# A decoder on one core: the ffn's weights loaded in an earlier stage and quantised in parts, x and the first attention's weights loaded in one block

**Profiler page.** How to read it: one execution, slowest core, us unless ns; L and a number is a source line. 1 busy time by engine, 2 the same in 40 slices (tenths; PEclk the granted TensorE clock), 3 DMA queues, 4 the chain that set the end, 5 groups by cost and what they waited for, 6 DMA issues and landing times. The chain is left out here.

```text
span 3242.8 us, 85996 instructions
## 1 busy us (share of the span) xinstructions
PE 2653.5 (82%) x33006; PEld 1936.8 (60%) x33006; DVE 2034.8 (63%) x3734; ACT 1574.7 (49%) x2946; POOL 1358.5 (42%) x1483
## 2 busy tenths in 40 slices
PE   1888888888858888867677779999999999996565
PEld 1667777777732222224466667888888888885333
DVE  4888888888857888848577743434334343434676
ACT  2555555555527777731233314344443434442565
POOL 1888888888832333314222212222222222220665
PEclk9899999999978999979799989999999999998576
DMA  3000000000013333300000020000000000000000
GB/s 119 2 1 0 0 0 0 0 0 0 0 36 91 92 92 92 90 13 0 27 26 26 26 68 6 7 5 7 6 7 7 6 7 5 7 4 28 13 16 23
DMA packets 94784, 77.50 MB, mean 24 GB/s; under 512 B 17520, under 2 KB 88560, under 8 KB 93424
## 3 DMA queue, kind: packets, MB, share of 16 engines
q1 hardware_dynamic: 94576, 74.35, 7.5%
HBM read 55.97 MB, written 17.04 MB: 23 GB/s over the span
## 5 line engine op out<-in xcount | busy, mean ns | idle before, releaser
L1319 DVE TENSOR_REDUCE x_mx<-x_ps 128x2 f16<-128x512 f32 x512 | 330.9, 682 | 49.7 <-PE x_ps L1383 47.5
L1288 ACT ACTIVATE x_e<-x_ps 128x512 f32<-128x512 f32 x512 | 292.0, 596 | 49.7 <-PE x_ps L1387 33.8
L365 POOL TENSOR_TENSOR x1s<-x1s,x1mx 128x1024 f32<-128x1024 f32 x32 | 60.8, 1901 | 541.9 <-DVE x1mx L361 541.9
L1383 PE MATMUL x_ps<-x_k,x_q 32*128 32x256 f16 x1024 | 196.1, 285 | 81.2 <-ACT x_e L1288 50.7
L1642 ACT ACTIVATE x_q<-x_ps,x_q_bias,x_q_scale 128x128 f32<-128x128 f32 x512 | 185.7, 467 | 158.3 <-PE x_ps L105 158.3
L435 ACT CAST x1oh<-x_ps 128x1024 f16<-128x1024 f32 x64 | 64.7, 1012 | 329.9 <-PE x_ps L427 329.9
L103 PE MATMUL a_ps<-ln_xha,a_wq 128*128 128x128 f16 x1024 | 180.2, 222 | 51.2 <-ACT a0v L605 44.1
L1383 PEld LDWEIGHTS x_ps<-x_k,x_q 32*128 32x128 f16 x1024 | 58.3, 93 | 263.4 <-DVE x_mx L1319 130.6
L554 POOL TENSOR_TENSOR a_w<-a_qsw,a_tab 128x512 f32<-128x512 f32 x128 | 176.7, 1380 | 57.4 <-ACT a_qsw L615 56.1
L1387 PE MATMUL x_ps<-x_q,x_k 32*128 32x256 f16 x1024 | 197.8, 287 | 1.7 <-ACT x_e L1288 1.4
L105 PE MATMUL x_ps<-x_chi,x_w 128*128 128x128 f16 x1024 | 181.3, 221 | 17.2 <-issue 17.2
(11 more groups left out here) (360 smaller groups left out, 9110.7 us busy)
## 6 DMA issues: line engine op xcount, KB each, us to landing
x_q<-x_q_rows SPq DMA_DIRECT2D x32, 256.0 KB, 2.8
x_k<-x_k_rows SPq DMA_DIRECT2D x32, 256.0 KB, 3.1
a_stage<-in_x_w SPq DMA_DIRECT2D x32, 256.0 KB, 2.6
x_vt<-in_ctx_v SPq DMA_DIRECT2D x32, 144.0 KB, 2.3
x_wt<-in_x_wt SPq DMA_DIRECT2D x4, 1028.0 KB, 5.7
x_all<-in_x SPq DMA_DIRECT2D x8, 512.0 KB, 8.0
x_cf<-in_ctx SPq DMA_DIRECT2D x32, 128.0 KB, 2.1
x_q_rows<-x_xhl SPq DMA_DIRECT2D x32, 128.0 KB, 1.7
```

Source lines behind the costliest of these rows:

```text
L1288: act.activation(e[:, u % ES].rearrange("p c n -> p (c n)"), s2_ps(u), ACT.Exp, scale=XT ** -0.5).then_inc(e_ready, 1)
L1319: dve.reduce_max(mx[:, p % 2, c:c + 2], s1_ps(u), AX).then_inc(mx_ready, 1)
L1383: return pe.matmul(s1_ps(u)[:, c], q[r, p % 4, g, c * P:(c + 1) * P], k[r, p % 4, g], start=True, stop=True)
```

**Old kernel.**

- median of 3 runs: 3246.2 us (3240.28 to 3254.96)
- profiled execution: 3244.57 us, its span 3242.8 us
- granted TensorE clock, mean: 0.937 of full speed
- TensorE busy: 2653.5 us (82%)
- VectorE busy: 2034.8 us (63%)
- ScalarE busy: 1574.7 us (49%)
- GpSimd busy: 1358.5 us (42%)
- stretch 0 to 62 us: TensorE busy 0.69 us, VectorE 28.82, ScalarE 11.30, DMA 45%
- stretch 2960 to 3025 us: TensorE busy 24.67 us, VectorE 34.98, ScalarE 14.23, DMA 9%

**Computes.**

```python
def _quant_dequant(v, axis):
    scale = jnp.max(jnp.abs(v), axis=axis, keepdims=True) / QMAX
    scale = jnp.maximum(scale, EPS)
    q = jnp.clip(jnp.round(v / scale), -QMAX, QMAX)
    return q * scale
...
w_gate_up = jax.random.normal(k2, (2 * I, H), dtype=jnp.float32) * H ** (-0.5)   # H, I = 256, 704
w_down = jax.random.normal(k3, (H, I), dtype=jnp.float32) * I ** (-0.5)
```

**Patch.** Loading at the start: the first block loads the identity alone. The weights of the first attention, x and the three constants are issued in one block, each weight piece with a staging buffer of its own, the first eighth of x behind the keys, the rest of x behind the weights. Means and centring stay on VectorE (the scale is folded in), the low halves of queries and keys go to GpSimd. The remaining x is waited for in the second tile.

The ffn's weights: a staging tensor is held through layer 1. The cross attention uses its front part for its Gram weights and, after these, loads both weight arrays of the ffn into it. The quantising block has no loads; it works in four parts (three of the first array, one of the second): maxima, scales and the second rounding step on VectorE, the first rounding step on ScalarE, the diagonals on GpSimd, four transposes into one PSUM bank and one copy for them, and one scale copy for each part.

```diff
-        x_in, id_in = sem("x_in"), sem("id_in")
+        id_in = sem("id_in")
         block = ctx.enter_context(nc.Block())
 
         @block.sync
         def _(sp):
             sp.dma_start(m.ident[:, :], m.d["ident"]).then_inc(id_in, 16)
-            for s in range(0, TILES, 4 if TILES >= 4 else TILES):
-                n = min(4, TILES)
-                sp.dma_start(m.x_all[:, s:s + n, :],
-                             m.d["x"][s * P:(s + n) * P, :].rearrange("(t p) d -> p t d", p=P)).then_inc(x_in, 16)
-            sp.wait_ge(x_in, 16 * (TILES // min(4, TILES)))
+            sp.wait_ge(id_in, 16)
...
+def load_gqa(m, d, wq, wk, wv, wo, rope, gb, mask, x_first, x_in, const_in):
+    nc = m.nc
+    with ExitStack() as ctx:
+        sizes = (("q0", 2048), ("q1", 2048), ("k", 1024), ("v", 1024), ("o0", 2048), ("o1", 2048))
+        st = {n: ctx.enter_context(nc.sbuf_tensor("stage_a0" + n, [P, c], F32)) for n, c in sizes}
+        mean = ctx.enter_context(nc.sbuf_tensor("mean_a0", [P, 16], F32))
+        sem = ctx.enter_context(Semaphores(nc, "a0w_"))
+        loaded = {n: sem("loaded_" + n) for n, _ in sizes}
+        summed, mean_set, centred = sem("summed"), sem("mean_set"), sem("centred")
+        high_done, low_done, wide_low_done = sem("high_done"), sem("low_done"), sem("wide_low_done")
+        flat = lambda w: w[:, :, :].rearrange("p c n -> p (c n)")
+        q, k, v = ([flat(w[i]) for i in range(2)] for w in (wq, wk, wv))
+        half = lambda a, i: a[:, 2048 * i:2048 * (i + 1)]
+        order = (("q0", [half(a, 0) for a in q]), ("q1", [half(a, 1) for a in q]), ("k", k), ("v", v),
+                 ("o0", [half(a[:, :], 0) for a in wo]), ("o1", [half(a[:, :], 1) for a in wo]))
+        centre = ("q0", "q1", "k")
+        block = ctx.enter_context(nc.Block())
+        @block.sync
+        def _(sp):
+            def load_x(i, landed):
+                rows = m.d["x"][i * X_PIECE * P:(i + 1) * X_PIECE * P, :]
+                sp.dma_start(m.x_all[:, i * X_PIECE:(i + 1) * X_PIECE, :],
+                             rows.rearrange("(t p) d -> p t d", p=P)).then_inc(landed, 16)
+            sp.dma_start(st["q0"][:, :], half(d["a0_q"], 0)).then_inc(loaded["q0"], 16)
+            sp.dma_start(st["q1"][:, :], half(d["a0_q"], 1)).then_inc(loaded["q1"], 16)
+            sp.dma_start(st["k"][:, :], d["a0_k"]).then_inc(loaded["k"], 16)
+            load_x(0, x_first)
+            sp.dma_start(st["v"][:, :], d["a0_v"]).then_inc(loaded["v"], 16)
+            sp.dma_start(st["o0"][:, :], half(d["a0_o"], 0)).then_inc(loaded["o0"], 16)
+            sp.dma_start(rope[:, :, :], d["rope"]).then_inc(const_in, 16)
+            sp.dma_start(gb[:, :], d["a0_gb"]).then_inc(const_in, 16)
+            sp.dma_start(mask[:, :], d["causal"]).then_inc(const_in, 16)
+            sp.dma_start(st["o1"][:, :], half(d["a0_o"], 1)).then_inc(loaded["o1"], 16)
+            for i in range(1, TILES // X_PIECE):
+                load_x(i, x_in)
+            sp.wait_ge(const_in, 48)
+        @block.scalar
+        def _(act):
+            for i, (n, (hi, lo)) in enumerate(order):
+                if n in centre:
+                    act.wait_ge(centred, i + 1)
+                    act.copy(hi, st[n][:, :]).then_inc(high_done, 1)
+                else:
+                    act.wait_ge(loaded[n], 16)
+                    act.activation(hi, st[n][:, :], ACT.Copy, scale=WS).then_inc(high_done, 1)
+        @block.vector
+        def _(dve):
+            def centre_heads(i, n):
+                w = st[n][:, :].rearrange("p (h d) -> p h d", d=P)
+                heads = w.shape[1]
+                dve.wait_ge(loaded[n], 16)
+                dve.reduce_sum(mean[:, 0:heads], w, AX).then_inc(summed, 1)
+                dve.wait_ge(summed, i + 1)
+                dve.tensor_scalar(mean[:, 0:heads], mean[:, 0:heads], WS / P, None, ALU.mult).then_inc(mean_set, 1)
+                dve.wait_ge(mean_set, i + 1)
+                dve.scalar_tensor_tensor(w, w, WS, spread(mean[:, 0:heads], P), ALU.mult, ALU.subtract).then_inc(centred, 1)
+                dve.wait_ge(centred, i + 1)
+            for i, n in enumerate(centre):
+                centre_heads(i, n)
+            for i, (n, (hi, lo)) in enumerate(order):
+                if n not in centre:
+                    dve.wait_ge(high_done, i + 1)
+                    dve.scalar_tensor_tensor(lo, st[n][:, :], WS, hi, ALU.mult, ALU.subtract).then_inc(wide_low_done, 1)
+        @block.gpsimd
+        def _(pool):
+            for i, (n, (hi, lo)) in enumerate(order):
+                if n in centre:
+                    pool.wait_ge(high_done, i + 1)
+                    pool.tensor_tensor(lo, st[n][:, :], hi, ALU.subtract).then_inc(low_done, 1)
...
-        flat = lambda w: w[:, :, :].rearrange("p c n -> p (c n)")
-        split_weights(m, [(d["a0_q"], flat(wq[0]), flat(wq[1]), 1), (d["a0_k"], flat(wk[0]), flat(wk[1]), 1),
-                          (d["a0_v"], flat(wv[0]), flat(wv[1]), 0),
-                          (d["a0_o"], wo[0][:, :], wo[1][:, :], 0)], "a0")
+        rope = sb("rope", [P, 2, SEQ])
+        gb = sb("gb", [P, 2, 4])
+        mask = sb("mask", [P, SEQ])
+        x_first, x_in, const_in = sem("x_first"), sem("x_in"), sem("const_in")
+        load_gqa(m, d, wq, wk, wv, wo, rope, gb, mask, x_first, x_in, const_in)
...
-            sp.dma_start(rope[:, :, :], d["rope"]).then_inc(const_in, 16)
-            sp.dma_start(gb[:, :], d["a0_gb"]).then_inc(const_in, 16)
-            sp.dma_start(mask[:, :], d["causal"]).then_inc(const_in, 16)
-            sp.wait_ge(const_in, 48)
+            sp.wait_ge(x_in, 16 * (TILES // X_PIECE - 1))
...
-                dve.wait_ge(const_in, 48)
...
+                dve.wait_ge(x_first, 16)
...
+                    if isinstance(t, int) and t == 1:
+                        dve.wait_ge(x_in, 16 * (TILES // X_PIECE - 1))
...
-        wt = sb("wt", [P, 2, 2 * HEADS // GRAM_PIECES, GRAM])
+        wt = stage[:, 0:GRAM_COLS].rearrange("p (i h n) -> p i h n", i=2, n=GRAM)
...
+            sp.wait_ge(wt_used, GRAM_PIECES)
+            sp.dma_start(stage[:, 0:F1_COLS], d["f1_gu"]).then_inc(f1_in, 16)
+            sp.dma_start(stage[:, F1_COLS:], d["f1_down"]).then_inc(f1_in, 16)
...
+            sp.wait_ge(f1_in, 32)
...
-def quantise_weights(m, ctx, ps, w1, w2, s1, s2):
-    nc, d = m.nc, m.d
+def quantise_weights(m, ctx, ps, stage, w1, w2, s1, s2):
+    nc = m.nc
     G1, C2 = 2 * FF // P, -(-FF // P)
     sb = lambda n, s, t=F32: ctx.enter_context(nc.sbuf_tensor("fw_" + n, s, t))
     sem = ctx.enter_context(Semaphores(nc, "fw_"))
-    wa = sb("wa", [P, G1, DM])
-    wb = sb("wb", [P, KC, FF])
+    wa = stage[:, 0:F1_COLS].rearrange("p (j n) -> p j n", n=DM)
+    wb = stage[:, F1_COLS:].rearrange("p (j n) -> p j n", n=FF)
     qa = sb("qa", [P, G1, DM], BF16)
     qb = sb("qb", [P, KC, FF], BF16)
+    rnd = sb("rnd", [P, 1])
     NS = G1 + KC
     st = sb("st", [P, 3, NS])
     diag = sb("diag", [P, NS, P])
-    loaded, chain, q_ready, diag_ready = sem("loaded"), sem("chain"), sem("q_ready"), sem("diag_ready")
+    parts = [(wa[:, a:min(G1, a + 4)], qa[:, a:min(G1, a + 4)], a, min(G1, a + 4)) for a in range(0, G1, 4)]
+    parts.append((wb, qb[:, :, :], G1, NS))
+    NP = len(parts)
+    rnd_set, top_ready, scale_ready, inv_ready = sem("rnd_set"), sem("top_ready"), sem("scale_ready"), sem("inv_ready")
+    rounded, q_ready, diag_ready = sem("rounded"), sem("q_ready"), sem("diag_ready")
     t_ready, t_left, r_ready, r_left = sem("t_ready"), sem("t_left"), sem("r_ready"), sem("r_left")
-    jobs = [(qa[:, j, c * P:(c + 1) * P], P, w1[:, c, j * P:(j + 1) * P]) for j in range(G1) for c in range(KC)]
-    jobs += [(qb[:, j, c * P:min(FF, (c + 1) * P)], min(FF, (c + 1) * P) - c * P, w2[0:min(FF, (c + 1) * P) - c * P, c, j * P:(j + 1) * P])
-             for j in range(KC) for c in range(C2)]
-    rows = [s1[:, j * P:(j + 1) * P] for j in range(G1)] + [s2[:, j * P:(j + 1) * P] for j in range(KC)]
+    groups = [([(qa[:, j, c * P:(c + 1) * P], P) for j in range(a, b)], w1[:, c, a * P:b * P], P, i)
+              for i, (_, _, a, b) in enumerate(parts[:-1]) for c in range(KC)]
+    last = FF - (C2 - 1) * P
+    groups += [([(qb[:, j, c * P:c * P + n], n) for j in range(KC)], w2[0:n, c, :], n, NP - 1)
+               for c, n in ((c, P if c < C2 - 1 else last) for c in range(C2))]
+    rows = [s1[:, a * P:b * P] for _, _, a, b in parts[:-1]] + [s2[:, :]]
     block = ctx.enter_context(nc.Block())
-    @block.sync
-    def _(sp):
-        sp.dma_start(wa[:, :, :], d["f1_gu"].rearrange("p (j n) -> p j n", n=DM)).then_inc(loaded, 16)
-        sp.dma_start(wb[:, :, :], d["f1_down"].rearrange("p (j n) -> p j n", n=FF)).then_inc(loaded, 16)
-        sp.wait_ge(loaded, 32)
     @block.vector
     def _(dve):
-        k = [0]
-        def link(ins):
-            k[0] += 1
-            ins.then_inc(chain, 1)
-            dve.wait_ge(chain, k[0])
-        dve.wait_ge(loaded, 32)
```

(110 more changed lines are left out.)

**Forecast.** Two places where TensorE waits for weights were taken as the bound, so savings in preparation come off the span directly: 3246.2 - 23.6 (start) - 17 (quantised ffn) = 3205.6 us; predicted 3205, range 3193 to 3219.

**Outcome.** The kernel now needs 1.2% less time.

The changed kernel took 3207.89 us (median of 4 runs, 3205.89 to 3218.3) against 3247.15 us (median of 4 runs, 3240.28 to 3254.96), a ratio of 0.9878 with a 95% interval of 0.9858 to 0.9898: 39 us less, inside the forecast range and near its point of 3205 us. The profiled execution took 3207.37 us, its span 3205.5 us, 37.3 less than before.

A forecast was written before the change was run, and what follows sets the result against it.

The forecast's parts named there:

- the first term: Start: the first block ends near 30.5 us, the rotary tables begin near 31.5 without a wait, 23.6 us less.
- the second: Quantised ffn: last transposes and copies end near 2983 us, the next stage begins near 2984, together 17 us less.
- this is 9.5 us beside it: Start: GpSimd takes low halves of queries and keys beside VectorE, 1.9 us per 1,024 columns, 9.5 us.
- waits on ScalarE: Start: VectorE has some 4 us of waits on ScalarE besides its 18.1 us of work.
- Mutual slowing: Both preparations: GpSimd and VectorE slow each other; with x transfers delaying attention, all 41 us lost, about 3248; no separate chance.
- The first landing: Start: only the identity ends the first block; first weight issue at about 3.2 us, landing at 8.4.
- the removed wait: Quantised ffn: with the weights already there, the maxima start near 2968.7 instead of 2976.42 us, 7.7 us less.
- the scales' matmuls run beside other work: Quantised ffn: 34 small copies (5.44 us) and the end's scale rows (5.84 of VectorE's idling) go beside other work.
- The early loads cost nothing ahead: Cross attention: the ffn weights' loads meet nearly idle queues and cost nothing.

**Why the prediction was right, and where it was wrong.**

The forecast was 3205 us, with a sum of 41 us: 23.6 at the start and 17 in the quantising of the ffn's weights. The measured median is 3207.89 us against 3247.15 (ratio 0.9878, 0.9858 to 0.9898). The direction and the two places hold, and so does the range; the first term does not, the second is somewhat too large, and that the total came so near is luck, as the last point says.

- **Main cause.** The kernel is faster because two stretches in which the rest of the program waited for weights became shorter: from the start of the program to the first rotary table 55.15 us became 37.17, and from the last addition of the cross attention to the first instruction of the last stage 36.11 became 20.64. Together that is 33.4 of the 37.3 us between the two profiled executions. At the start 13.5 us are the earlier first weight (VectorE began on it at 22.13 us and now at 8.61); the other 4.5 are the work and waits behind it, 33.0 us before and 28.6 now, whose parts no run tells apart. In the quantising some 8 us are the early loads and 7.4 the split into parts: with the two loads put back the stretch was 28.71 us. Each part alone keeps its gain: with the start alone changed the tables began at 37.13 us and the ratio was 0.9965 (0.9942 to 0.9988); with the ffn's weights alone the quantising stretch was 22.1 us and the ratio 0.9948 (0.9924 to 0.9973).

- **The step that failed: "this is 9.5 us beside it".** The prediction put the low halves of queries and keys on GpSimd beside VectorE at no cost, let the tables begin near 31.5 us and counted 23.6 us. They began at 37.17, 18.0 us earlier than before. GpSimd's three subtractions took 11.8 us (4.06 + 4.64 + 3.10), and they were not free for VectorE, as the two engines excluded each other: a VectorE instruction on 16 columns, plain 0.17 us, took 3.74 and ended with GpSimd's subtraction (19.53 and 19.51 us); 1,024 columns, plain 1.22, took 2.87; two of 2,048, plain 4.49, took 6.41. That is 7.1 us of waiting (3.57 + 1.65 + 1.92). The prediction's waits on ScalarE, put at 4 us, were 2.14, which gave some of it back. With GpSimd's three subtractions put on VectorE all these took their plain times and the tables began at 33.60 us, with the same transfers of x in flight. Mutual slowing had been named as the strongest way to the other side, at 41 us; it was real but far smaller, as the start with GpSimd in it was 3.6 us longer than without. The Trainium skill, "SBUF — State Buffer", section "Who interferes with whom", says that VectorE and GpSimd share a pair of ports under an exclusive lock held for the whole instruction. The ends of the first pair here, 19.51 and 19.53 us, agree. The Trainium skill says in the same section that a tensor_reduce never contends on this chip. The trace agrees: in the quantising of the ffn's weights three maxima of 1,024, 768 and 1,408 columns (1.19, 0.92 and 1.59 us) ran beside GpSimd's diagonals, where 1,024 columns without GpSimd took 1.22 and 1,408 columns took 1.61 in the kernel before.

- **The first landing.** The prediction put the first weight's issue at 3.2 us and VectorE's first pass at 8.4; they were at 3.47 and 8.61, which cost 0.2 us. x was in flight until shortly after 30 us, and the tiles did not wait for it.

- **The ffn's weights: right in kind, mis-sized by 1.5 us.** Forecast were 7.7 us for the removed wait and 17 in all; measured 15.47. The wait went from 11.55 us to 4.01, which is 7.54; putting the two loads back into the quantising block gave a wait of 7.55 us and a stretch of 28.71 us instead of 20.64. Behind the first maximum the work took 16.6 us where the prediction had 15.3. It had the scales' matmuls run beside other work, but they stood in the way of the transposes: VectorE's second copy of the first part waited 1.82 us for TensorE, which ran eight fp32 matmuls of the scales (2.02 us) between the transposes of that part. The granted clock was 0.50 then, after 12.4 us without work on TensorE; the eight matmuls of the next part took 1.18 us at 0.94. Some 0.4 us more is again GpSimd: of two rounding steps of 1,024 columns on VectorE the first, issued 0.04 us after one of GpSimd's diagonals, took 1.12 us and the second 0.68.

- **The early loads cost nothing ahead.** As forecast: the two loads landed within 8.2 us, 103 us before their first reader, and over the 14 us around them the compute engines waited for the same things and equally long as in the kernel before. With the ffn's part alone, the stages between the tables and the quantising took 2905.95 us, against 2909.71 before.

- **What made the total come nearer than the terms.** The sum was 41, the two stretches gave 33.4, and the medians differ by 39. In the two profiled executions 3.0 us more come from the last stage (241.83 to 238.87 us) and 0.9 from the stages between, none of whose compute instructions were changed. In four other executions the last stage took 238.89 to 239.97 us, the longest of them with the ffn code of before. So most of the 3 us is a long execution, and up to 1.1 us stays open. The scatter between executions goes with TensorE's granted clock: in 19 executions of the kernel before, the time rose from 3237.65 us at a mean clock of 0.944 to 3264.1 at 0.926. One slope through the 43 timed executions with a clock on record, of the kernel before, the changed kernel and the two with one part alone, is 1.5 us for 0.001 of clock. By this estimate, at equal clock, the changed kernel is 31 us faster than before (95% interval 28 to 33), the start alone 18 (16 to 19) and the ffn's weights alone 13 (11 to 15). So the parts add up, and they agree with the stretches in the traces (33.4, 18.0 and 14.0); the ratios of medians (28 us for the two parts together, 33 to 46 for the whole) mix in the clock. The change is worth 31 to 33 us. That the median lies 3 us from the forecast is luck: the sum was about 8 us too large, and the changed kernel's executions had clocks of 0.939 to 0.943, against 0.937 in the profiled one of before.

**What to carry to other kernels.**

When a stage has to wait for weights that a stage ahead could load, look for the idle time ahead of the first reader: here that wait came off in full, and the change of block stayed (11.55 us became 4.01). The loads met a queue that carried one load of 128 KB in some 32 us there. Before work is moved from VectorE to GpSimd, check whether the two would run on SBUF tiles at the same time: here the move took 5.6 us of work from VectorE, brought it 7.1 us of waiting for GpSimd and 2.1 of idling, and the start was 3.6 us shorter without it. A point that is hit by a sum whose terms miss is worth splitting by stage: the events that end each preparation tell what the total hides. Where the granted clock differs between executions, compare the times at equal clock before a few microseconds are believed.

**What the runs showed of the hardware.**

- A VectorE instruction can wait for a whole GpSimd instruction, however small it is itself: 16 columns waited 3.57 us. VectorE's maxima beside GpSimd's diagonals did not wait. It also works the other way: GpSimd's second subtraction of 2,048 columns, issued while VectorE was centring the keys, took 4.64 us instead of 4.06, and that of 1,024 columns 3.10, where half of 4.06 is 2.03.
- The same code ran at different granted clocks in different executions: over the 120 us at the start of the second attention the mean was 0.76 before, 0.83 after the change and 0.66 with GpSimd left out of the loading block, with 898, 936 and 812 matmuls done in them. The stages between the two preparations took 2905.95 to 2923.27 us in six executions, a spread of 17 us, half of what the change is worth. Over whole executions, 0.001 of mean clock went with about 1.5 us (an estimate from 43 executions, 3205.89 to 3264.1 us at 0.921 to 0.944).
- The transfers of x and the weights together moved 299 GB/s over 8 to 36 us, with the DMA engines 84% busy, and no VectorE instruction became longer by it: with GpSimd left out of the loading block, at 301 GB/s, its passes of 2,048 columns took 2.29 us, as in the kernel before at 49.47 us, with the DMA engines 3% busy.
